# A DLRM tower: pairs of (field, value) on the partitions and table lookups by two digits of the id, in groups of 256 samples

### Which function is being tuned?

```python
VOCAB = [12500, 1250, 1000, 1250, 12500, 125000, 125000, 125000,
         1250, 1000, 12500, 1000, 1250, 12500, 1250, 1250]
e = jnp.stack([tbl_s[ids[:, s]] for s in range(16)], axis=1)      # (2048, 16, 16)
A = jnp.repeat(r_x0, 16, axis=1)                                  # (2048, 624, 16)
Bm = jnp.repeat(e, 39, axis=2).reshape(2048, 624, 16)
z = jnp.einsum('bnh,bnd,nk,khd,kd->bkh', A, Bm, alpha, w, hv[..., 0])
h = jnp.concatenate([z.reshape(2048, 256), dense_ctx], axis=1)
h = jnp.maximum(h @ W_top1 + b_top1, 0.0)                         # 272 -> 512
h = jnp.maximum(h @ W_top2 + b_top2, 0.0)                         # 512 -> 256
y = h @ W_top3                                                    # 256 -> 1
```

### What was edited?

The work is cut differently. Each of the 256 values of the embeddings takes part in one field, and 38 of them reach into a second one: the pairs (field, value) are laid on partitions, 128 of looked-up tables ("outer"), 128 of gathered tables and the last looked-up one ("inner"), and the second fields of those that have one as a third tile ("left"), in 114 rows, with h in three parts. The host lays x0 out row by row for these pairs, so a group loads four units of 128x2048 floats and one of 128x1536. The products are made in place in these buffers, a ring of six.

Nine tables instead of seven are looked up on TensorE, in four quarters of 512 samples: VectorE splits an id into a low digit (id and 127) and a high digit (id shifted by 7), which go out to memory and come back broadcast over the partitions. One one-hot on the low digit selects the row in a table laid out as 128 low digits by 8 high digits times 16 values; a comparison with the high digit, multiplied with the PSUM result, keeps one of eight blocks, and float32 matmuls ("fold") add up the blocks. Rows beyond 1024 take two further steps. Seven tables stay with indirect DMA. Layers 1 and 2 run in plain float32 for every group. On TensorE, layer 1 of group g-1 stands ahead of the transposes of group g, and the spread into the left tile stands behind the contraction of the first tile.

```diff
+LOOKED_UP = [1, 3, 8, 12, 14, 2, 15, 9, 11]
+GATHERED = [0, 4, 5, 6, 7, 10, 13]
+NL, NG = len(LOOKED_UP), len(GATHERED)
+LAST = NL - 1
...
+def pair_tables():
+
+    outer = [(first_f(s * D + d), s * D + d) for s in OUTER for d in range(D)]
+    inner = [(first_f(s * D + d), s * D + d) for s in GATHERED + [LOOKED_UP[LAST]] for d in range(D)]
+    extra = [(last_f(i), i) for i in range(FLAT) if last_f(i) != first_f(i)]
+    left = extra * HH
+    left = left + [(-1, -1)] * (P - len(left))
+    return outer, inner, left, len(extra)
...
+            sp.wait_ge(digits_ready, 4)
+            for d_out, tile in ((low_d, low_h), (high_d, high_h)):
+                sp.dma_start(d_out[0:8, :].rearrange("n (c j) -> (n c) j", c=16), tile[:, 0, :]).then_inc(digits_out, 16)
+                sp.dma_start(d_out[8:9, :].rearrange("n (c j) -> (n c) j", c=16), tile[0:16, 1, :]).then_inc(digits_out, 16)
+            sp.wait_ge(digits_out, 64)
+
+            def load_digits(q):
+                cols = slice(q * QB, (q + 1) * QB)
+                if q >= 2:
+                    sp.wait_ge(onehot_ready, NL * (q - 1))
+                sp.dma_start(lows[:, q % 2, :, :], low_d[:, cols].unsqueeze(0).broadcast_to([P, NL, QB])).then_inc(
+                    lows_in[q % 2], 16)
+                if q >= 2:
+                    sp.wait_ge(masked_ready, NSTEP * (q - 1))
+                sp.dma_start(highs[:, q % 2, :, :], high_d[:, cols].unsqueeze(0).broadcast_to([P, NL, QB])).then_inc(
+                    highs_in[q % 2], 16)
+
+            def load_main(g, tile, a):
+                u = main_unit(g, tile, a)
+                if u >= RING:
+                    sp.wait_ge(contracted, u - RING + 1)
+                elif u >= RING - 2:
+                    sp.wait_ge(split_done, 3)
+                sp.dma_start(xm[:, u % RING, :, :].rearrange("p h b -> p (h b)"), x0_main[g, tile, a]).then_inc(
+                    xm_in[u % RING], 16)
+
+            def load_left(g):
                 if g >= 2:
+                    sp.wait_ge(left_contracted, g - 1)
+                sp.dma_start(xl[:, g % 2, :, :].rearrange("p u b -> p (u b)"), x0_left[g]).then_inc(xl_in[g % 2], 16)
...
+            load_digits(0)
+            for tile, ns in enumerate(REST_TILES):
+                for at, n in enumerate(ns):
+                    sp.dma_start(high_rest[32 * at:32 * at + 32, tile, :],
+                                 high_d[n:n + 1, :].broadcast_to([32, B])).then_inc(rest_in, 16)
+            load_main(0, 0, 0)
+            load_main(0, 0, 1)
+            load_digits(1)
+            load_main(0, 1, 0)
+            load_main(0, 1, 1)
+            load_left(0)
             sp.dma_start(w1z_sb[:, :, :], w1z.rearrange("(a p) n -> p a n", p=P)).then_inc(mlp_in, 16)
+            sp.dma_start(w1d_sb[:, :, :], w1d.rearrange("p (a n) -> p a n", a=2)).then_inc(mlp_in, 16)
             sp.dma_start(w2_sb[:, :, :], w2.rearrange("(a p) n -> p a n", p=P)).then_inc(mlp_in, 16)
+            sp.dma_start(dense_sb[:, :], dense_t).then_inc(mlp_in, 16)
+            for g in range(1, GROUPS):
+                if g in (2, 4):
+                    load_digits(g // 2 + 1)
+                for tile in range(2):
+                    for a in range(2):
+                        load_main(g, tile, a)
+                load_left(g)
...
+            def take_rows(q, j):
+
+                what = STEPS[j]
+                dve.wait_ge(looked, NSTEP * q + j + 1)
+                if j == 0:
+                    dve.wait_ge(highs_in[q % 2], 16 * (q // 2 + 1))
+                    if q == 0:
+                        dve.wait_ge(rest_in, 16 * len(REST))
+                    else:
+                        dve.wait_ge(folded, q)
+                ps = look_ps[(NSTEP * q + j) % 2]
+                if what == LAST:
+                    if q >= 2:
+                        dve.wait_ge(last_folded, 2 * (q - 1))
+                    out, digits, rows, n = masked_last[:, q % 2, :], highs[:, q % 2, LAST, :], high_row, P
+                elif what in ("rest0", "rest1"):
+                    tile = REST_AT.index(j)
+                    out, digits = masked[:, j, :], high_rest[:, tile, q * QB:(q + 1) * QB]
+                    rows, n = rest_row, 32 * len(REST_TILES[tile])
+                else:
+                    out, digits, rows, n = masked[:, j, :], highs[:, q % 2, what, :], high_row, P
+                dve.scalar_tensor_tensor(out[0:n], digits[0:n], rows[0:n], ps[0:n, :], ALU.is_equal,
+                                         ALU.mult).then_inc(masked_ready, 1)
+
+            def multiply(g, tile, a):
+                u = main_unit(g, tile, a)
+                dve.wait_ge(xm_in[u % RING], 16 * (u // RING + 1))
+                if tile == 0:
+                    dve.wait_ge(outer_copied, g // 2 + 1)
+                    value = outer_ps[:, g % 2 * GB:(g % 2 + 1) * GB]
+                else:
+                    dve.wait_ge(inner_copied, g + 1)
+                    value = inner_ps[:, 0:GB]
+                x = xm[:, u % RING, :, :]
+                dve.tensor_tensor(x, x, value.unsqueeze(1).broadcast_to([P, 8, GB]), ALU.mult).then_inc(product_ready, 1)
+
+            def multiply_left(g):
+                dve.wait_ge(xl_in[g % 2], 16 * (g // 2 + 1))
+                dve.wait_ge(left_spread, g + 1)
+                x = xl[0:LROWS, g % 2, :, :]
+                dve.tensor_tensor(x, x, left_ps[0:LROWS, 0:GB].unsqueeze(1).broadcast_to([LROWS, LU, GB]),
+                                  ALU.mult).then_inc(left_ready, 1)
...
+                multiply(g, 1, 0)
+                multiply(g, 1, 1)
+                multiply_left(g)
+                q = g // 2 + 1
+                if q < QUARTERS:
+                    if g % 2 == 0:
+                        for n in range(5):
+                            make_onehot(q, n)
+                        for j in range(6):
+                            take_rows(q, j)
+                    else:
+                        for n in range(5, NL):
+                            make_onehot(q, n)
+                        for j in range(6, NSTEP):
+                            take_rows(q, j)
+                if g < GROUPS - 1:
+                    multiply(g + 1, 0, 0)
+                    multiply(g + 1, 0, 1)
...
+            def look_up(q, j):
+                what, at = STEPS[j], NSTEP * q + j
+                if at >= 2:
+                    pe.wait_ge(masked_ready, at - 1)
+                ps = look_ps[at % 2]
+                if what in ("rest0", "rest1"):
+                    ns = REST_TILES[REST_AT.index(j)]
+                    pe.wait_ge(onehot_ready, NL * q + max(ns) + 1)
+                    for c in range(PARTS):
+                        for i, n in enumerate(ns):
+                            first = NL * P + 32 * REST.index(n)
+                            last = pe.matmul(ps[32 * i:32 * i + 32, :], parts[:, c, first:first + 32], onehot[:, n, :],
+                                             start=(c == 0), stop=(c == PARTS - 1), skip_group_check=True)
+                else:
+                    pe.wait_ge(onehot_ready, NL * q + what + 1)
+                    for c in range(PARTS):
+                        last = pe.matmul(ps[:, :], parts[:, c, what * P:(what + 1) * P], onehot[:, what, :],
+                                         start=(c == 0), stop=(c == PARTS - 1))
+                last.then_inc(looked, 1)
+
+            def fold_outer(q):
+
+                pe.wait_ge(masked_ready, NSTEP * q + LAST_STEP)
+                if q >= 1:
+                    pe.wait_ge(product_ready, main_unit(2 * q - 1, 0, 1) + 1)
+                for t in range(2):
+                    for c in range(4):
+                        pe.matmul(outer_ps[32 * c:32 * c + 32, :], fold[:, t, :], masked[:, STEP_OF[2 * c + t], :],
+                                  start=(t == 0), stop=False, skip_group_check=True)
+                for c in range(4):
+                    last = pe.matmul(outer_ps[32 * c:32 * c + 32, :], fold_rest[:, c, :], masked[:, REST_AT[c // 2], :],
+                                     start=False, stop=True, skip_group_check=True)
+                last.then_inc(folded, 1)
+
+            def place_inner(g):
+
+                pe.wait_ge(masked_ready, NSTEP * (g // 2) + LAST_STEP + 1)
+                if g >= 1:
+                    pe.wait_ge(product_ready, main_unit(g - 1, 1, 1) + 1)
+                pe.matmul(inner_ps[:, 0:GB], fold_last, masked_last[:, g // 2 % 2, g % 2 * GB:(g % 2 + 1) * GB],
+                          start=True, stop=False, skip_group_check=True).then_inc(last_folded, 1)
+                pe.wait_ge(gathered[g % 2], gathered_by(g))
+                for t in range(TPG):
+                    last = pe.matmul(inner_ps[0:NG * D, t * P:(t + 1) * P], e_all[:, g * TPG + t, :], ident,
+                                     start=False, stop=True, skip_group_check=True)
                 last.then_inc(transposed, 1)
 
+            def spread_left(g):
```

(282 more changed lines are left out.)

658 lines of the change are left out of this document (218 added, 440 removed).

### What does the profiler show before the change?

One profiled execution on the slowest core, in us unless ns is written; L12 is line 12 of the kernel. 1 busy time (PEld: TensorE's weight loads), 2 busy tenths in 40 slices (PEclk: granted clock), 3 DMA queues, 4 the chain that ended last, 5 costly groups with the idle time before them and its releaser, 6 DMA issues. The chain is left out here.

```text
span 254.1 us, 5619 instructions
## 1 busy us (share of the span) xinstructions
PE 176.6 (69%) x2426; PEld 134.7 (53%) x2426; DVE 171.3 (67%) x218; ACT 80.5 (32%) x219; POOL 156.1 (61%) x151
## 2 busy tenths in 40 slices
PE   0296066969886779899797409932990597099994
PEld 0285066859663447677564307710870375076873
DVE  0999225974989999999689049607840973496821
ACT  2416781114950025011741150133116020603032
POOL 2689877877877777877787777737777770000000
PEclk9999555555775899999999957985897599559999
DMA  6999999998000059169119504920790096000000
GB/s 233 281 243 243 198 234 213 204 292 295 8 5 9 9 129 207 18 138 198 21 26 227 98 6 103 212 35 6 157 187 9 9 216 125 0 0 3 0 3 1
DMA packets 12052, 29.23 MB, mean 115 GB/s; under 512 B 4316, under 2 KB 7260, under 8 KB 9980
## 3 DMA queue, kind: packets, MB, share of 16 engines
q1 hardware_dynamic: 5212, 20.22, 36.3%
q10 hardware_dynamic: 2160, 7.34, 10.3%
q0 software_dynamic: 4656, 1.32, 4.3%
HBM read 28.86 MB, written 0.01 MB: 114 GB/s over the span
## 5 line engine op out<-in xcount | busy, mean ns | idle before, releaser
L336 POOL DMA_INDIRECT e_all<-tbl,ids_sb x144 | 154.6, 1074 | 51.9 <-issue 47.0
L700 PE MATMUL bank<-prod,coef 128*32 128x256 f32 x640 | 47.8, 421 | 40.0 <-DVE prod L602 40.0
L602 DVE TENSOR_TENSOR prod<-x_main,bank 128x2048 f32<-128x2048 f32 x32 | 72.5, 2280 | 2.4 <-issue 1.3
L539 DVE TENSOR_SCALAR onehot<-ids_h,masks_sb 125x1024 bf16<-125x1024 f16 x128 | 54.6, 487 | 13.8 <-PE bank L659 13.2
L659 PE MATMUL bank<-parts,onehot 125*128 125x48 bf16 x1024 | 45.6, 199 | 23.7 <-DVE onehot L539 17.5
L659 PEld LDWEIGHTS bank<-parts,onehot 125*128 125x128 bf16 x1024 | 42.0, 109 | 31.0 <-DVE onehot L539 10.7
L700 PEld LDWEIGHTS bank<-prod,coef 128*32 128x32 f32 x640 | 18.3, 117 | 54.5 <-DVE prod L602 41.6
L427 ACT ACTIVATE spread<-e_all 128x128 f32<-128x128 f32 (+3 forms) x128 | 28.8, 323 | 39.3 <-DMA e_all<-tbl,ids_sb 39.3
L573 DVE SCALAR_TENSOR_TENSOR splits<-bank,splits 128x512 fp32r<-128x512 f32 x12 | 8.3, 689 | 38.0 <-ACT splits L438 38.0
L707 PE MATMUL bank<-splits 128*128 128x256 f32 x96 | 26.6, 308 | 0.4 <-ACT splits L455 0.4
L708 PE MATMUL bank<-splits 128*128 128x256 f32 x96 | 25.5, 297 | 0.0
(11 more groups left out here) (52 smaller groups left out, 134.4 us busy)
## 6 DMA issues: line engine op xcount, KB each, us to landing
x_main<-x_m SPq DMA_DIRECT2D x16, 512.0 KB
x_last<-x_l SPq DMA_DIRECT2D x8, 1024.0 KB
prod<-ids_t ACTq DMA_DIRECT2D x14, 512.0 KB, 10.8
e_all<-tbl,ids_sb POOLq DMA_INDIRECT x144
spread<-dense_t SPq DMA_DIRECT2D x8, 128.0 KB
prod<-small_tables SPq DMA_DIRECT2D x1, 512.0 KB, 5.2
w1z_sb<-w1z SPq DMA_DIRECT2D x1, 512.0 KB
w_sb<-w SPq DMA_DIRECT2D x1, 512.0 KB
```

Of the source, the lines that this page charges most:

```text
L336: pool.indirect_dma_start(out=e_all[:, t * E + s * D:t * E + (s + 1) * D], out_offset=None, in_=tables[s], in_offset=bass.IndirectOffsetOn ...
L539: dve.tensor_scalar(onehot[:, at % SLOTS, :], ids_h[:, n, a * HALF:(a + 1) * HALF], row_sb[:, i:i + 1], None, ALU.is_equal).then_inc(oneho ...
L602: dve.tensor_tensor(prod[:, c, :, :], x0[:, p, :, :], value_bank(g, c // 2)[:, c % 2 * GB:(c % 2 + 1) * GB].unsqueeze(1).broadcast_to([P, ...
L700: last = pe.matmul(z_ps[p][32 * q:32 * q + 32, a * GB:(a + 1) * GB], coef[:, c, 4 * a + q, :], prod[:, c, 4 * a + q, :], start=(c == 0 and ...
```

### How long did it take before?

| | before |
|---|---|
| time of the three runs, us | 254.12, 253.52, 253.37 |
| span of the profiled execution, us | 254.1 |
| PE (TensorE matmuls) busy | 176.6 us, 69% |
| DVE (VectorE) busy | 171.3 us, 67% |
| ACT (ScalarE) busy | 80.5 us, 32% |
| POOL (GpSimd) busy | 156.1 us, 61% |
| moved by DMA | 29.23 MB, mean 115 GB/s |

### What was expected?

The prediction took the loads to pace the loop, with some TensorE waits: 159 + 37 + 12 = 208 us, a start of 8 and a tail of 16 to 20, about 234 us; TensorE alone 223. It predicted 235 us, range 217 to 264.

### What happened to the run time?

Change in run time: -8.2%.

The kernel after takes 232.75 us (median of 4 runs, 232.52 to 233.31) against 253.82 us before; the ratio is 0.918, with a 95% interval of 0.916 to 0.921. The prediction was 235 us, 217 to 264. Executions of one kernel fall into fast and slower ones; the ratios and intervals here are those of the fast ones.

What follows compares the result with a forecast made beforehand.

Steps and rivals of the forecast that it cites:

- TensorE's work per group: In the group loop: layers 1 to 3 8.5 us, contractions 6.3, placing and spreading 1.8, lookup and fold 4.8, together 21.4 us.
- a tail of 12: At the kernel's end, in the count by TensorE alone: 12 us after six groups of 21.4 us and two of 16.5.
- the loads as the pace of the loop: In the group loop: 51 MB of loads set the pace, 208 us, with some waits of TensorE on top.
- The sum by the loads: Whole kernel: loads of 159 + 37 + 12 = 208 us, a start of 8, a tail of 16 to 20, about 234 us.
- The way to a slower kernel: In x0's loads: distinct rows also come at 207 GB/s, 51 MB take 247 us, end at 270 us; slower given 0.16.
- the start: Ahead of the group loop: weights land near 50 us by TensorE's count; the loads' count has 8 us for the digits' round trip.
- By TensorE alone: Whole kernel: weights near 50 us, six groups of 21.4, two of 16.5, a tail of 12, together 223 us.
- the gathers: On the indirect DMA: they fall from 144 to 112, take about 146 us at 1.07 us and a pause each, no longer set the end.

### Why was the prediction right in the number and wrong in what sets the pace?

**The cause of the outcome.** The kernel before was held by its gathers. Each group needed 18 of them; for the last five groups ScalarE waited for the last of the 18, and the groups followed each other every 23 us. With two tables' gathers left out and all other work kept, the groups came every 14.2 us and the kernel took 215.5 us instead of 250.1. The new kernel never waits for a gather in its loop (with 144 gathers instead of 112 it took 232.8 us, the same). It is as long as TensorE's list, with VectorE's selections inside the lookups: 61.7 us until TensorE may begin group 0, 15 us for group 0 and the lookups behind it, and 154.0 us from the first layer 1 on. With half of layer 1 left out the last part fell to 144.6 us; with half of x0 left out it stayed at 153.9. So the step from 253.8 to 232.75 us is the exchange of a loop paced by gathers for a loop paced by TensorE. It is not that a group of the new layout costs less: without lookups it takes 15.8 us, and 14.2 in the old layout when gathers do not hold it. Whether the old layout could look up those two tables as well and keep that pace was not run.

**Right: TensorE's work per group.** The prediction added two records of 0.225 us for a float32 matmul of 256 columns and 0.073 us for a 32-column record, and gave 21.4 us for a group with lookups, 16.5 without, and a tail of 12. Measured: 20.7 and 22.6 in turn, 15.8, and 13.1 for what follows the last of these. The largest blocks agree line by line: 3.65 us for layer 2's eight matmuls against 3.6.

**Wrong: the loads as the pace of the loop.** The prediction took 250 GB/s for x0, a guess between two stretches of the kernel before, and concluded that the loop runs at the pace of the loads with waits of TensorE on top. The distinct rows of 8 KB in 128 partitions came at 379 to 393 GB/s. With half of each x0 unit left out from the seventh on, 13.6 MB, the kernel took 232.85 us, the same, and the load queue waited 115 us for TensorE. The sum by the loads, 234 us, met the measured time by luck. The way to a slower kernel, x0 at 207 GB/s and 270 us, failed with it. The Trainium skill, "HBM Reference", section "Specifications (TRN2)", puts a core that streams alone at about 425 GB/s; an estimate by that page is 94 us for the 39.8 MB of x0, against 159 in the prediction. The trace is between, and nearer to the page.

**Mis-sized: the start.** By TensorE alone the prediction had 223 us, with the weights landing near 50 us. They were waited for until 61.7 us: they are issued behind seven transfers of digits and x0, and the DMA engines were full all through the wait (270 GB/s from 41 to 62 us). Here, and not in the loop, TensorE waited for loads. That one term is wrong by 12 us; a shorter group 0, 15 us to the first layer 1 where a full group of 21 was counted, took back some 6. Moving the wait from the head of the loop to the first layer 1 brought 12.2 us (220.55 us).

**Said, but not priced: the gathers.** The prediction said that 112 gathers no longer set the end, and that held. Its 146 us for them does not follow from its own row, 154.6 us busy and 47.0 us between for 144, which gives 157; they took 142 us (108.0 and 33.8), because each took 0.96 us instead of 1.07. It did not read the kernel before as gather-bound: the idle TensorE of its second half was the sign, and ScalarE's waits for gathers its cause. The time of the kernel before was given, so this cost nothing in the number, but it is the reason for the gain.

### What carries over to other kernels?

Before counting what a new layout costs, find what the old one waits for: here 32 gather instructions were worth about 35 us in the old kernel and nothing in the new one, where TensorE asks for a group's gathers later than they come. With 144 gathers the last began at 184.6 us in the new kernel, and the last of them was used at 208 us; in the old one it began at 208.4. Look at who waits for whom before calling a kernel bound by its loads: in the loop the load queue waited for buffers, and 13.6 MB less changed nothing, but at the start TensorE waited for loads. Put a wait for late data in front of its first use and not in front of the loop; that placement alone was worth 12.2 us of 232.75.

### What was not expected of the hardware?

Some gathers of the kernel before take up to 3.65 us instead of 0.945, and the four longest end 0.12 us behind the end of an unbroken run of one-hots on VectorE. The two timelines side by side (start, length):

```profile
17.56 3.25 DVE L539 TENSOR_SCALAR onehot<-ids_h,masks_sb 125x1024 bf16<-125x1024 f16 x8
20.73 0.55 DVE L546 TENSOR_REDUCE e_all<-bank 128x128 f32<-128x384 f32 x1
21.19 3.25 DVE L539 TENSOR_SCALAR onehot<-ids_h,masks_sb 125x1024 bf16<-125x1024 f16 x8
```

```profile
17.60 3.33 POOL L336 DMA_INDIRECT e_all<-tbl,ids_sb  x1 [0.30 <-issue]
21.23 3.33 POOL L336 DMA_INDIRECT e_all<-tbl,ids_sb  x1 [0.30 <-issue]
```

The first gather begins with a run of eight one-hots and ends just behind it; the next begins 0.30 us later, when the next eight have begun, and lasts as long again. The 144 gathers took 154.6 us where 144 x 0.945 is 136, so 18.5 us went into longer gathers, most of it in the first 75 us. The Trainium skill, "SBUF — State Buffer", section "🔬 SBUF: two separate sides", describes a port pair that VectorE and GpSimd share as an exclusive lock, held for a whole instruction; these rows fit it, if the lock passes from one one-hot to the next. It is not the whole account: in another run of eight, from 70.42 to 73.67 us, two gathers passed in 1.35 and 1.28 us. No run here took the one-hots away to measure it.

The rate of x0's loads nearly doubled between the two kernels with the DMA engines full in both: 178 to 267 GB/s before, where 512 KB went to 64 partitions at a time and the last megabyte was broadcast rows, and 379 to 393 after, with 1 MB of distinct rows for 128 partitions. Which of the two differences does it was not run.
